# Five tiles of the fullest expert list run while stage one drains

## The diff under test

After step 46 `base` already holds most of each list's count. In step 50 VectorE picks the list with the most rows by those counts, and writes the start and the weights of the first five tiles, all from that list. SyncE loads these tiles after the scatters of the groups up to 46 alone; `normalise` of tiles 0 and 1 moves into steps 51 and 52, the last ranks on TensorE stand behind tile 0's first layer, and the plan of the other 50 tiles is split over the chunks of tiles 0 and 1. GpSimd's wait for a row buffer falls away in the drain. The number of tiles stays 55.

```diff
+        EARLY = V
...
# SyncE
+            sp.wait_ge(early_ready, 2)
+            sp.wait_ge(w_low, E)
+            early_weights = weights_of(0)
+            early_rows = [rows_of(k) for k in range(EARLY)]
+            sp.wait_ge(h_summed, NQ)
+            load_weights(0, early_weights)
+            for q in range(U):
+                sp.wait_ge(listed[q], 16 * TQ * (NQ // U - (0 if q <= 3 else 1)) + (16 if q == U - 1 else 0))
+            load_rows(0, early_rows[0])
+            load_rows(1, early_rows[1])
+            load_weights(1, early_weights)
+            for k in range(2, EARLY):
+                load_rows(k, early_rows[k])
             sp.wait_ge(ends_ready, 1)
...
-            sp.wait_ge(plan_ready, 1)
-            sp.wait_ge(w_low, E)
-            first_weights = [weights_of(k) for k in range(2)]
-            first_rows = [rows_of(k) for k in range(2)]
-            load_weights(0, first_weights[0])
-            sp.wait_ge(filled, 16 * (E + 1))
-            for q in range(U):
-                sp.wait_ge(listed[q], 16 * TQ * (NQ // U) + (16 if q == U - 1 else 0))
-            for k in range(2):
-                load_rows(k, first_rows[k])
-            load_weights(1, first_weights[1])
             def load_tile(k, v, i=0):
+                if isinstance(k, int) and k < EARLY:
+                    w_from = early_weights
+                else:
                     w_from = weights_of(k)
+                if isinstance(k, int) and k == EARLY - 2:
+                    sp.wait_ge(plan_ready, 1)
+                    sp.wait_ge(filled, 16 * (E + 1))
+                    for q in range(U):
+                        sp.wait_ge(listed[q], 16 * TQ * (NQ // U) + (16 if q == U - 1 else 0))
...
# TensorE
-            for m in range(NQ + 1, LAST + 1):
+            for m in range(NQ + 1, NQ + 3):
                 step(m, (m - 1) % U)
...
             def tile(k, v, i=None):
                 first_layer(k, v, range(2, FC))
+                if isinstance(k, int) and k == 0:
+                    ranks(NQ + 3)
+                    pe.wait_ge(row_copied, NQ + 1)
+                if isinstance(k, int) and k == V - 1:
+                    pe.wait_ge(base_ready, NQ + 1)
...
# ScalarE
+            turned_high(0)
+            step(NQ + 3, (NQ + 2) % U)
             act.activation(warm[:], zeros[:, 0:1], ACT.Gelu)
-            turned_high(0)
...
# VectorE: early_key, early_top, early_choice, early_bases, early_sums, early_starts stand
# between the parts of step NQ + 1 (ten small operations, each behind the one before)
+            def early_key():
+                tt(part_count[:], base[0:1, 0, :], base0, ALU.subtract).then_inc(early_step, 1)
+                dve.wait_ge(early_step, 1)
+                dve.scalar_tensor_tensor(out=part_key[:], in0=part_count[:], scalar=8.0,
+                                         in1=cst0[:, C_TIE:C_TIE + E], op0=ALU.mult, op1=ALU.add)\
+                    .then_inc(early_step, 1)
...
+                if isinstance(m, int) and m == NQ + 2:
+                    normalise(0, 0, 16, range(TJ))
+                if isinstance(m, int) and m == NQ + 3:
+                    r_top()
+                    r_below()
+                    r_key()
+                    r_keytop()
+                    r_chosen()
+                    turned_low(0)
+                    normalise(1, 1, 16, range(TJ))
+                    r_shift()
+                    r_scaled()
+                else:
+                    for f in late:
+                        f()
...
-            for m in range(NQ + 1, LAST + 1):
+            for m in range(NQ + 1, NQ + 4):
                 step(m, (m - 1) % U)
-                if m == NQ + 3:
-                    dve.wait_ge(base_ready, NQ + 1)
-                    dve.tensor_copy(base_i[:], base[0:1, 0, :]).then_inc(ends_ready, 1)
-                    plan()
+            dve.wait_ge(base_ready, NQ + 1)
+            dve.tensor_copy(base_i[:], base[0:1, 0, :]).then_inc(ends_ready, 1)
+            plan_counts()
...
                     dve.tensor_tensor(hidden[:, 1, c, :], full[:, c, :], hidden[:, 0, c, :].bitcast(F32),
                                       ALU.subtract).then_inc(low_done, 1)
+                    if isinstance(k, int) and k == 0:
+                        (plan_rest, plan_passed, plan_experts, plan_before)[c]()
+                    if isinstance(k, int) and k == 1 and c == 0:
+                        plan_starts()
...
-            normalise(0, 0, 16, range(TJ))
-            turned_low(0)
-            normalise(1, 1, 16, range(TJ))
             for_tiles(dve, tile)
...
# GpSimd
-                if exists(j):
+                if exists(j) and not (isinstance(m, int) and m > NQ):
```

More of the change, by code:

```diff
@@ L67 @@
 C_PLACE = C_K + NT
-C_END = C_PLACE + SEQ
+C_EW = C_PLACE + SEQ
+C_TIE = C_EW + E
+C_END = C_TIE + E
 def build(nc, x_main, x_tail, w_main, w_tail, vecs, posT, b_ri, c_hp, c_ph, wg, w1, w2, consts, out):
@@ L160, in build @@
         start_f = sb("start_f", [1, 3, NT])
+        part_count = sb("part_count", [1, E])
+        part_key = sb("part_key", [1, E])
+        part_top = sb("part_top", [1, 1])
+        fullest = sb("fullest", [1, E])
+        its_base = sb("its_base", [1, 2, E])
+        its_start = sb("its_start", [1, 2])
+        taken = sb("taken", [1, E + 1])
+        rem = sb("rem", [1, E])
+        ahead = sb("ahead", [1, E])
         start_i = sb("start_i", [1, NT], I32)
@@ L221, in build @@
             sem("plan_step"), sem("ends_ready"), sem("plan_ready"), sem("filled"))
+        early_step, early_ready = sem("early_step"), sem("early_ready")
         raw_landed = sem("raw_landed")
@@ L271, in build @@
         LAST = NQ + 4
+        EARLY = V
+        assert (NTOK - 3 * TQ * B) // E >= EARLY * TILE
         assert NQ // U == E + 1
@@ L341, in _ @@
                 .then_inc(filled, 16)
-            sp.wait_ge(plan_ready, 1)
-            sp.wait_ge(w_low, E)
-            first_weights = [weights_of(k) for k in range(2)]
-            first_rows = [rows_of(k) for k in range(2)]
-            load_weights(0, first_weights[0])
-            sp.wait_ge(filled, 16 * (E + 1))
-            for q in range(U):
-                sp.wait_ge(listed[q], 16 * TQ * (NQ // U) + (16 if q == U - 1 else 0))
-            for k in range(2):
-                load_rows(k, first_rows[k])
-            load_weights(1, first_weights[1])
             def load_tile(k, v, i=0):
-                if not (isinstance(k, int) and k < 2):
+                if isinstance(k, int) and k < EARLY:
+                    w_from = early_weights
+                else:
                     w_from = weights_of(k)
-                if not (isinstance(k, int) and k >= NT - 2):
+                if isinstance(k, int) and k == EARLY - 2:
[3 more added lines that the diff above has]
+                        sp.wait_ge(listed[q], 16 * TQ * (NQ // U) + (16 if q == U - 1 else 0))
+                if not (isinstance(k, int) and (k >= NT - 2 or k < EARLY - 2)):
                     rows_from = rows_of(k + 2)
@@ L728, in _ @@
             dve.memset(one_e[:], 1.0)
+            dve.memset(taken[:], 0.0)
             dve.memset(chosen[:], 0.0).then_inc(memsets_done, 1)
@@ L825, in w2_low_part @@
                 tt(w[:, 3, :], raw[:, 1], w[:, 2, :].bitcast(F32), ALU.subtract).then_inc(w_low, 1)
[L827 to L837, removed]
+            cst0 = cst[0:1, :]
+            base0 = cst0[:, C_BASE:C_BASE + E]
@@ new lines, in _, with early_top @@
+            grid_k = cst0[:, C_K:C_K + NT - EARLY]
+            def early_key():
[4 more added lines that the diff above has]
+                    .then_inc(early_step, 1)
+            def early_top():
+                dve.wait_ge(early_step, 2)
+                dve.tensor_reduce(part_top[:], part_key[:], AX, ALU.max).then_inc(early_step, 1)
@@ new lines, in early_choice, with early_bases @@
+            def early_choice():
+                dve.wait_ge(early_step, 3)
+                dve.tensor_scalar(fullest[:], part_key[:], part_top[:], None, ALU.is_equal).then_inc(early_step, 1)
+            def early_bases():
+                dve.wait_ge(early_step, 4)
+                tt(its_base[:, 0, :], fullest[:], base0, ALU.mult)
+                tt(its_base[:, 1, :], fullest[:], cst0[:, C_EW:C_EW + E], ALU.mult).then_inc(early_step, 1)
+                dve.tensor_scalar(taken[:, 0:E], fullest[:], float(EARLY), None, ALU.mult).then_inc(early_step, 1)
@@ new lines, in early_sums, with early_starts @@
+            def early_sums():
+                dve.wait_ge(early_step, 6)
+                dve.tensor_reduce(its_start[:], its_base[:], AX, ALU.add).then_inc(early_step, 1)
+            def early_starts():
+                dve.wait_ge(early_step, 7)
+                tiles = cst0[:, C_GRID:C_GRID + EARLY]
+                dve.tensor_scalar(start_i[:, 0:EARLY], tiles, its_start[:, 0:1], None, ALU.add)\
+                    .then_inc(early_ready, 1)
```

(72 more changed lines are left out.)

## The computation

```python
h = tok(x, W, b, token, pos)                       # [128, 197, 128]
h = h + s5(layernorm(h), lambda_real, lambda_imag, B, C, D, log_step)   # scan over the 197 tokens
# experts, on layernorm(h):
raw = einsum('bnd,de->bne', x, w_gating)
idx1 = argmax(softmax(raw));  gate1 = top1 / (top1 + top2 + 1e-9)
xn = layernorm(x) * gamma
hidden = gelu(einsum('ecd,edh->ech', xn_of_expert, w1))
h = h + gate1 * einsum('ech,ehd->ecd', hidden, w2)  # of the one chosen expert
```

## Baseline

| what | value |
|---|---|
| time, median of 3 runs | 928.91 us |
| profiled execution, its own time | 927.14 us |
| its span | 925.3 us |
| TensorE busy | 856.8 us, 93% |
| VectorE busy | 787.2 us, 85% |
| granted TensorE clock, mean over the span | 0.97 |
| TensorE busy in 530 to 540 us / 540 to 560 us / 560 to 600 us | 0.28 us / 5.41 us / 40.00 us |
| granted clock in the same three stretches | 0.60 / 0.51 / 1.00 |
| the plan on VectorE (first operation begins, last ends) | 533.54, 538.32 us |

### One profiled run, no edit

How to read it: one execution, slowest core, us unless ns; L and a number is a source line. 1 busy time by engine, 2 the same in 40 slices (tenths; PEclk the granted TensorE clock), 3 DMA queues, 4 the chain that set the end, 5 groups by cost and what they waited for, 6 DMA issues and landing times.

```text
span 925.3 us, 18931 instructions
## 1 busy us (share of the span) xinstructions
PE 856.8 (93%) x4405; PEld 644.5 (70%) x4405; DVE 787.2 (85%) x3173; ACT 501.1 (54%) x1270; POOL 605.4 (65%) x671
## 2 busy tenths in 40 slices
PE   6999999998999999899899509999999999999994
PEld 4577676675766776676667407888888888888882
DVE  3699998998998998999899827889989888898983
ACT  2344453343443443344345107877878778787782
POOL 0267776776776777777677731666666666666666
PEclk8999999999999999999999959999999999999997
DMA  7345344335334344344430175776777677677760
GB/s 255 106 137 195 132 173 163 137 132 193 134 139 158 135 172 154 131 164 153 154 129 27 33 217 164 255 249 234 258 239 253 237 234 254 230 245 244 238 245 11
DMA packets 70422, 164.49 MB, mean 178 GB/s; under 512 B 10457, under 2 KB 45991, under 8 KB 57056
## 3 DMA queue, kind: packets, MB, share of 16 engines
q1 hardware_dynamic: 56320, 137.33, 42.7%
q0 software_dynamic: 13344, 26.26, 8.8%
q10 hardware_dynamic: 704, 0.37, 0.1%
HBM read 78.12 MB, written 29.62 MB: 116 GB/s over the span
## 4 chain that ended last, share of the span: by engine, by line
PE 40%; DVE 36%; issue 14%; ACT 4%; POOL 2%; DMA 1%; POOLq 0%; DVEq 0%; ACTq 0%; SPq 0%
DVE states L1020 7%; DVE decayed L1012 6%; PE ps_o L517 4%; PE ps_o L520 4%; PE ps_o L518 4%; DVE st L873 4%; DVE st L970 4%; DVE v_t L1039 4%; ACT u_t L649 3%; PE ps_bu L520 3%; PE ps_bu L517 3%; PE ps_h L529 3%; PE ps_bu L518 3%; PE ps_h L539 3%; PE ps_ut L520 1%
## 5 line engine op out<-in xcount | busy, mean ns | idle before, releaser
L1198 POOL DMA_INDIRECT out<-xm,place_i x220 | 238.4, 1084 | 139.0 <-issue 96.4
L1141 POOL DMA_INDIRECT lists<-rows,dest x197 | 199.9, 1015 | 58.7 <-issue 49.0
L625 ACT ACTIVATE u_b<-ps_ht,nmr,rs 128x128 f32<-128x128 f32 x197 | 74.1, 456 | 269.3 <-DVE nmr L991 269.3
L410 PE MATMUL ps_h<-xm,wm 128*128 128x512 f32 x392 | 180.2, 603 | 3.5 <-DMA wt<-w_tail 3.5
L1104 DVE TENSOR_TENSOR hidden<-xm,hidden 128x512 fp32r<-128x512 f32 x220 | 151.7, 690 | 14.8 <-ACT xm L706 12.8
L410 PEld LDWEIGHTS ps_h<-xm,wm 128*128 128x128 f32 x392 | 72.3, 195 | 76.2 <-issue 72.5
L424 PE MATMUL ps_o<-rhs_v,v_t 128*128 128x134 f32 x394 | 86.0, 300 | 19.3 <-DVE states L1020 18.2
L424 PEld LDWEIGHTS ps_o<-rhs_v,v_t 128*128 128x128 f32 x394 | 63.3, 191 | 47.7 <-DVE states L1020 24.5
L1012 DVE SCALAR_TENSOR_TENSOR decayed<-states,lam,ps_bu 128x256 f32<-128x256 f32 x196 | 93.1, 475 | 0.0
L1126 POOL TENSOR_TENSOR ve<-mv,eps_t 128x4 f32<-128x4 f32 (+1 forms) x100 | 19.3, 193 | 108.1 <-DVE mv L978 107.2
L1126 POOL TENSOR_TENSOR rows<-ve,half_t 128x8 f32<-128x8 f32 (+1 forms) x50 | 87.1, 1742 | 4.2
(11 more groups left out here) (178 smaller groups left out, 2073.5 us busy)
## 6 DMA issues: line engine op xcount, KB each, us to landing
w_t<-w_all SPq DMA_DIRECT2D x55, 1024.0 KB, 5.0
xm<-x_main SPq DMA_DIRECT2D x49, 1024.0 KB
xm<-lists SPq DMA_DIRECT2D x55, 264.0 KB, 3.9
xt<-x_tail SPq DMA_DIRECT2D x49, 152.0 KB
out<-xm,place_i POOLq DMA_INDIRECT x220
lists<-rows,dest POOLq DMA_INDIRECT x197, 3.0
raw<-w SPq DMA_DIRECT2D x12, 256.0 KB, 3.9
lists<-filler SPq DMA_DIRECT2D x7, 264.0 KB, 4.0
```

Source lines behind the costliest of these rows:

```text
L410: pe.matmul(ps_h[:], wm[:, c, :], xm[:, XSLOT[q], c, :], start=(c == 0), stop=False)
L1141: pool.indirect_dma_start(out=lists, out_offset=bass.IndirectOffsetOnAxis(ap=dest[:, qs, t:t + 1], axis=0), in_=rows[:, qs, t, R_H:R_H + L ...
L1198: pool.indirect_dma_start(out=out, out_offset=bass.IndirectOffsetOnAxis(ap=place_i[:, v, j:j + 1], axis=0), in_=res[:, v, j, :], in_offset ...
```

## A guess before measuring

The prediction took a chain between two stages, not an engine, as the bound: stage two waits for all scatters. Tile 0 starts 23 us earlier, 14 us remain at tile 1, 928.9 - 14 = 914.9; it predicted 914.5 us, range 908.5 to 921.

## On the chip

Change in run time: -2.4%.

The changed kernel takes 904.86 us (median of 4 runs, 904.74 to 907.98), against 928.44 us before (median of 4, 927.77 to 929.31): the ratio is 0.9755, 95% interval [0.9739, 0.9770].

A forecast was written before the change was run, and what follows sets the result against it.

The forecast's parts named there:

- the path: Start of stage two: it waits for all scatters, then 55 tiles keep TensorE nearly always busy, so time gained reaches the end.
- part of the gain is given back in the drain: Drain and first tiles: tile 0 normalised 23 us earlier, of which 14 us remain at the low half of tile 1.
- the sum for the drain: Drain to tile 1: its low half comes near 548.5 instead of 562.70, 14 us sooner.
- 5.0 us after the last scatter they need is issued: Scatter of step 46 to row request: the same 5.0 us as before, then 2.9 us to the first normalisation.
- 1 us was counted: Ahead of the scatter of step 46: eight small VectorE operations add about 1 us.
- idle for 2 us in step 51: VectorE ahead of normalising tile 0: free at 526.23 plus 1 us, idle about 2 us until about 529.3.
- a slip of 4 us: Rest of the drain: slips by 4 us, so step 52 chooses at about 534.4 instead of 530.25.
- 2.6 us of plan between VectorE's chunks: Tile 0 on VectorE: the remaining plan, about 2.6 us, lies between its chunks, putting tile 1's low half near 548.5.
- 5 us were counted at the low clock: Tile 0's first layer on TensorE: about 5 us at the low clock, so the last ranks come near 540.
- its way to a slower kernel: SyncE's loads for tiles 2 and 3 come late, TensorE idles at low clock, about 932 us; slower had chance 0.05.
- from there the pace is as before: Tiles after the low half of tile 1: unchanged pace, so the 14 us lead gives 914.9 us.

## Afterwards

### Why the prediction was wrong in its size and right in its mechanism

**The main cause.** The kernel took 904.86 us instead of 928.44 us chiefly because tile 0 no longer waits for the last three groups' scatters, the fillers and the plan: its rows are asked for 13.57 us after step 50, the first of the drain, begins (521.43 from 507.86) and not 39.10 us after (549.77 from 510.67). By the low half of the fifth tile (VectorE's last part of it before its products) 17.6 us are gained of the 22.3 us between the profiled spans. When the same kernel waited for the scatter of one more group, its rows were asked for 7.62 us later, the fifth tile came 7.19 us later, and it took 911.6 us.

**Right: the path.** The prediction held that stage two starts when the rows can be loaded, and that what the first tiles gain reaches the end. Of the 17.6 us that the fifth tile gains, none is lost in the 50 tiles after it, and TensorE is busy for all 40.00 us between 560 and 600 us. It also held that part of the gain is given back in the drain, which it is: rows are asked for 25.5 us sooner by the mark of step 50, and 17.6 us are left at the fifth tile.

**Wrong: the sum for the drain, 14 us where 17.6 us came.** Counted from the start of step 50, it put the request for the rows at 15.7 us, step 52's choice of experts at 23.7, the low half of tile 0 at 24.3 and that of tile 1 at 37.8; measured were 13.57, 20.82, 20.93 and 33.10. These terms of it were too large:

- The prediction took from the profile before that rows are asked for 5.0 us after the last scatter they need is issued. Early, it was 3.46 us (517.97 to 521.43). The ten small operations that pick the list put that scatter off by 0.4 us, where 1 us was counted. The 5.0 us held a delay that belongs to the old order: SyncE sent 1 MB of weights at 544.76, with the last scatter at 544.74. With the weights of tile 0 sent after the rows, in one run of the kernel before, the distance was 2.52 us. The change sends these weights at 514.47, ahead of the scatter. The Trainium skill, "DMA: Bandwidth & Descriptors", section "Queues, rings and completion order", says that a DMA engine takes turns, packet by packet, between the queues that have work. The traces agree with a shared engine: the scatter came about 2.5 us later beside the weights, less than the 5.0 us that the weights take to land.
- So VectorE did not stand idle for 2 us in step 51, as the prediction had it. Its last state update began at 524.10, and by then tile 0 was there: it normalised from 524.37, with no wait between them. Step 52 chose at 528.68; from the start of step 50 that is 1.2 us later than before (20.82 us instead of 19.58), where a slip of 4 us was forecast.
- From VectorE's first low part of tile 0 to the low half of tile 1 the prediction counted 6.5 us, with 2.6 us of plan between VectorE's chunks; it took 5.2 us (535.73 to 540.96).

The term between them was about right: from the low half of tile 0 to the ranks, behind the first layer, 5 us were counted at the low clock, and 4.65 us passed (528.79 to 533.44) at a granted clock of 0.65 on average, between the levels of 1.2 and 2.4 GHz.

These bring the low half of tile 1 to 33.1 us after the start of step 50, against 52.0 before: 18.9 us. Of that 1.4 us were lost again by tile 3, most of it in the 0.91 us that TensorE waited for the weights of tile 2. They went out at 542.68, behind fillers that SyncE could not send before 535.42 and that kept it until 542.63; the products of tile 0, which free the weights' buffer, had ended at 541.11. This is the mechanism that the prediction named as its way to a slower kernel; it came, with one microsecond instead of the whole lead.

**Wrong: "from there the pace is as before".** 4.7 us of the 22.3 us between the profiled spans come from stretches that the prediction left out because the change gives them no other work, and here the runs show two causes.

- In stage one, 2.8 us. Before, VectorE stopped for 0.27 us ahead of one and the same instruction once in every pass of seven steps, and that step took 9.97 us instead of 9.61 us: six times 0.36 us, 2.2 us. The change adds one memset at the start of VectorE's program, and the stops are gone. With one memset of the kernel before split in two, and nothing else, it took 0.9973 of its time [0.9961, 0.9985], 2.5 us less. With the added memset moved behind the loop the stops came back and the changed kernel took 907.36 us. The rest is about what the changed kernel was ahead by already when the first group's places were written, 0.7 us (41.93 us against 42.67); its cause is not shown. The Trainium skill, "Runtime: NRT & Kernel Launch", section "Instruction fetch mechanics", says that each engine fetches its instructions in blocks and that a taken branch out of the window fetched forces a stall. The branch does not explain this stop: it lies in the middle of a pass, in the fourth of seven steps. That it hangs on the place of the loop would fit a fetch in blocks, but no record here shows the fetch, so what the 0.27 us are stays open.
- In stage two, 1.8 us. Its tiles took 6.43 us before and 6.39 us after. With the nine new tiles and twelve columns of constants only declared in the kernel before, its tiles took 6.385 us and it took 0.9976 of its time [0.9963, 0.9989], 2.4 us less. So the shift of the tiles in SBUF is the cause; which tile's address matters, and on which engine's access, was not tried.

The two side effects, each timed alone, bring 2.5 and 2.4 us. Taken off the 23.6 us between the medians they leave about 19 us for the early tiles. Had both been foreseen and nothing else, the forecast would have been near 910 us; the rest of the miss is the sum for the drain.

**A part that does nothing alone.** The change also takes out GpSimd's wait for a row buffer in the drain. Before, GpSimd stood 4.0 us in it ahead of the last four scatters. Left out alone it brought nothing (1.0007 [0.9992, 1.0022]): the weights still stood behind the fillers, and rows asked for 3.0 us sooner, by the mark of step 50, travelled beside them and took 5.17 us instead of 2.87 us.

### What to carry to other kernels

Where one stage hands over through memory, ask what the first pieces of the next stage really need, and open all their gates at once: rows, weights and plan. One of them alone can gain nothing, as with the wait that GpSimd lost.

A distance read from a profile, like issue to landing, contains what was in flight beside it. Before it is used for a new order, look at what else was sent at that moment.

An edit moves instructions and data that it never touches. Differences of a quarter of a per cent far from the edit came from each of the two here; an edit that only declares, or only splits an instruction, measures it.

### What the runs showed of the hardware that was not expected

- One instruction more at the start of VectorE's program removed a stop of 0.27 us per pass of a loop that begins much later; the step is 0.36 us shorter by it, the kernel 0.27%.
- A shift of tiles in SBUF changed the time of a tile of 24 products and 8 turns on TensorE from 6.43 to 6.385 us, at a granted clock of 1.00 in both.
- An indirect scatter issued 0.02 us ahead of 1 MB of weights let the rows be asked for 5.03 us later; 0.42 us ahead of them it was 2.65 us. That rests on one trace of each; with 0.03 us it was 5.20 us, and with the weights sent after the rows 2.52 us.
